# Node features to rows, layer norm, router and choice of two experts as one phase; tile ranges packed into one word

## What was changed

A new phase, `gnn_to_experts`, replaces `add_transposed`, `norm_transpose` and `route` of layer 0. It is written out tile by tile: TensorE turns features back, VectorE adds and takes statistics, ScalarE takes roots in six groups of tiles and normalizes, TensorE turns the rows again and computes the router for pairs of tiles. The normalized features overwrite `nf`. The first four expert matrices are loaded during this phase. `expert_mlp` is now a phase of its own, converts the first matrix before the features, and splits the gates after the features on VectorE. In `adjacency`, a tile's range is one packed word: four registers are read for four tiles, and each engine unpacks with register operations.

```diff
-            ranges = sb(ctx, "ranges", [1, NRANGE, 3], I32)
+            ranges = sb(ctx, "ranges", [1, NRANGE], I32)
...
-            phase(add_transposed, "gnn", sems, bank, sb, ident, x_rows, nf)
...
-            xt = sb(ctx, "xt", [128, KD, NP])
-            phase(norm_transpose, "n1", sems, sb, x_rows, ident, eps_t, bank, xt, False)
-            phase(expert_mlp, A, sems, sb, bank, xt, x_rows, ident, gate_dram, gate_parts_dram)
+            gates = sb(ctx, "gates", [RT, NT, 8])
+            raw = [sb(ctx, f"raw{b}", [128, KD, D]) for b in range(4)]
+            raw_in = [nc.alloc_semaphore(name=f"e0_raw_in_{b}") for b in range(4)]
+            phase(gnn_to_experts, A, sems, sb, bank, ident, eps_t, nf, x_rows, gates, raw, raw_in)
+            phase(expert_mlp, A, sems, sb, bank, nf, x_rows, ident, gate_dram, gate_parts_dram, gates, raw, raw_in)
...
-                then(nc.vector.tensor_scalar(range_i[:, 2:3], even[:, :], 1, None, ALU.arith_shift_right))
-                then(nc.vector.tensor_copy(last[:, :], range_i[:, 2:3]))
-                nc.vector.tensor_scalar(range_i[:, 2:3], last[:, :], 1.0, None, ALU.subtract).then_inc(tiles_done, 1)
-                nc.vector.tensor_copy(range_i[:, 0:1], first[:, :]).then_inc(tiles_done, 1)
-                nc.vector.scalar_tensor_tensor(out=range_i[:, 1:2], in0=last[:, :], scalar=2.0, in1=first[:, :],
-                                               op0=ALU.mult, op1=ALU.add).then_inc(tiles_done, 2)
+                then(nc.vector.tensor_scalar(even[:, :], even[:, :], 1, None, ALU.arith_shift_right))
+                then(nc.vector.tensor_scalar(last[:, :], even[:, :], 1.0, float(1 << PACK_BITS), ALU.subtract, ALU.mult))
+                nc.vector.tensor_tensor(range_i[:, :], last[:, :], first[:, :], ALU.add).then_inc(tiles_done, 1)
...
-            at = [[eng.alloc_register(f"a_range{b}_{k}_{tag}") for k in range(AHEAD * 3)] for b in range(2)]
-            turns = eng.alloc_register(f"a_turns_{tag}")
+            at = [[eng.alloc_register(f"a_range{b}_{k}_{tag}") for k in range(AHEAD)] for b in range(2)]
+            turns, first, past = (eng.alloc_register(f"a_{n}_{tag}") for n in ("turns", "first", "past"))
...
-                eng.reg_load(at[t // AHEAD % 2], ranges[0:1, t:t + AHEAD, :].rearrange("p t k -> p (t k)"))
-
-        def tile_range(eng, at, t):
-            regs = at[t // AHEAD % 2][t % AHEAD * 3:]
-            return (eng.snap(regs[0], min_val=0, max_val=NCH - 1), eng.snap(regs[1], min_val=SPAN, max_val=NCH + SPAN - 1))
+                eng.reg_load(at[t // AHEAD % 2], ranges[0:1, t:t + AHEAD])
+
+        def tile_range(eng, at, first, past, t):
+            packed = at[t // AHEAD % 2][t % AHEAD]
+            eng.reg_alu(first, packed, (1 << PACK_BITS) - 1, ALU.bitwise_and)
+            eng.reg_alu(past, packed, PACK_BITS, ALU.arith_shift_right)
+            eng.reg_alu(past, past, 2, ALU.mult)
+            eng.reg_add(past, past, first)
+            begin_at = eng.snap(first, min_val=0, max_val=NCH - 1)
+            return begin_at, eng.snap(past, min_val=SPAN - 2, max_val=NCH + SPAN - 3) + 2
...
-                        act.reg_add(turns, turns, ranges_at[t // AHEAD % 2][t % AHEAD * 3 + 2])
+                        act.reg_alu(rounds, ranges_at[t // AHEAD % 2][t % AHEAD], PACK_BITS, ALU.arith_shift_right)
+                        act.reg_add(turns, turns, rounds)
...
+def gnn_to_experts(nc, A, sems, sb, bank, ident, eps_t, nf, x_rows, gates, raw, raw_in):
+
+    (w_in, b2_zero, back, added, stat_done, aggr_done, std_done, rstd_done, shift_done, normed, turned, copied, hid_mm, hid_done,
+     lg_mm, step, ex_done, iota_done, top_done) = sems(*("j_" + s for s in (
+         "w_in b2_zero back added stat aggr std rstd shift normed turned copied hid_mm hid lg_mm step exp iota top").split()))
+    count = E0
+    groups = [(0, 2), (2, 5), (5, 10), (10, 15), (15, 20), (20, 25)]
+    group_of = [i for i, (a, b) in enumerate(groups) for t in range(a, b)]
+    pairs = [(t, min(t + 2, NT)) for t in range(0, NT, 2)]
...
+        xn = sb(ctx, "xn", [RT, 4, D])
+        rh = sb(ctx, "rh", [128, 2, 2 * RT])
...
+        p_back, p_turn, p_hid, p_lg = bank[0:3], bank[3:5], bank[5:7], bank[7]
...
+                sp.wait_ge(b2_zero, START + 1)
+                sp.dma_start(b2[:, 0:count], A["L0_ffn_router_b2"].rearrange("(o n) -> o n", o=1).broadcast_to((RT, count)))\
+                  .then_inc(w_in, 16)
+                for m in range(4):
+                    sp.dma_start(raw[m][:, :, :], A[EXPERT_W[m % 3]][m // 3].rearrange("(k p) n -> p k n", p=128)).then_inc(raw_in[m], 16)
...
+                def backs(a, b):
+                    for t in range(a, b):
+                        pe.wait_ge(added, START + t - 2)
+                        for k in range(KD):
+                            ins = nc.tensor.transpose(p_back[t % 3][0:RT, k * 128:(k + 1) * 128], nf[:, k, t * RT:(t + 1) * RT], ident[:, :])
+                        ins.then_inc(back, 1)
+                def hidden(n):
+                    a, b = pairs[n]
+                    pe.wait_ge(copied, START + b)
+                    pe.wait_ge(hid_done, START + n - 1)
+                    for k in range(KD):
+                        ins = nc.tensor.matmul(p_hid[n % 2][:, 0:(b - a) * RT], w1[:, k, :], nf[:, k, a * RT:b * RT],
+                                               start=(k == 0), stop=(k == KD - 1))
+                    ins.then_inc(hid_mm, 1)
+                def logits(n):
+                    a, b = pairs[n]
+                    pe.wait_ge(hid_done, START + n + 1)
+                    for t in range(a, b):
+                        ins = nc.tensor.matmul(p_lg[0:RT, t * 8:t * 8 + 8], rh[:, n % 2, (t - a) * RT:(t - a + 1) * RT], w2[:, :],
+                                               start=True, stop=True)
+                given = 0
+                for t in range(NT):
+                    ahead = min(NT, t + 8)
+                    backs(given, ahead)
+                    given = max(given, ahead)
+                    pe.wait_ge(normed, START + t + 1)
+                    pe.wait_ge(copied, START + t - 1)
+                    for k in range(KD):
+                        ins = nc.tensor.transpose(p_turn[t % 2][:, k * RT:(k + 1) * RT], xn[:, t % 4, k * 128:(k + 1) * 128], ident[0:RT, 0:RT])
+                    ins.then_inc(turned, 1)
+                    if t == 0:
+                        pe.wait_ge(w_in, START + 64)
+                    if t > 1 and t % 2 == 0:
+                        hidden(t // 2 - 1)
+                    if t > 2 and t % 2 == 1:
+                        logits(t // 2 - 1)
+                hidden(len(pairs) - 1)
+                logits(len(pairs) - 2)
+                logits(len(pairs) - 1)
+                def roots(i):
+                    a, b = groups[i]
+                    act.wait_ge(aggr_done, START + b)
+                    nc.scalar.activation(std[:, a:b], mean_var[:, a:b, 1], ACT.Sqrt, bias=eps_t[0:RT, :], scale=1.0).then_inc(std_done, 1)
+                def norm(t):
+                    act.wait_ge(shift_done, START + group_of[t] + 1)
+                    act.wait_ge(turned, START + t - 3)
+                    nc.scalar.activation(xn[:, t % 4, :], x_rows[:, t, :], ACT.Identity, bias=shift[:, t:t + 1], scale=rstd[:, t:t + 1])\
+                      .then_inc(normed, 1)
+                def copy(t):
+                    act.wait_ge(turned, START + t + 1)
+                    nc.scalar.activation(nf[:, :, t * RT:(t + 1) * RT], p_turn[t % 2][:, 0:KD * RT].rearrange("p (k r) -> p k r", k=KD),
+                                         ACT.Copy).then_inc(copied, 1)
+                def relu(n):
+                    a, b = pairs[n]
+                    act.wait_ge(hid_mm, START + n + 1)
+                    act.wait_ge(lg_mm, START + n - 1)
+                    nc.scalar.activation(rh[:, n % 2, 0:(b - a) * RT], p_hid[n % 2][:, 0:(b - a) * RT], ACT.Relu, bias=b1[:, :], scale=1.0)\
+                      .then_inc(hid_done, 1)
+                roots(0)
+                for t in range(NT):
+                    norm(t)
+                    if t > 0:
+                        copy(t - 1)
+                    if t > 2 and t % 2 == 1:
+                        relu(t // 2 - 1)
+                    i = group_of[t]
+                    if t == groups[i][1] - 1 and i + 1 < len(groups):
+                        roots(i + 1)
+                copy(NT - 1)
+                relu(len(pairs) - 2)
+                relu(len(pairs) - 1)
...
+                lasts = [b - 1 for a, b in groups]
+                for s in range(NT + 5):
+                    if s < NT:
+                        dve.wait_ge(back, START + s + 1)
+                        nc.vector.tensor_tensor(x_rows[:, s, :], x_rows[:, s, :], p_back[s % 3][0:RT, 0:D], ALU.add).then_inc(added, 1)
+                    if s - 3 in lasts:
+                        i = lasts.index(s - 3)
+                        a, b = groups[i]
```

(129 more changed lines are left out.)

47 lines of the change are left out of this document (11 added, 36 removed).

## What the kernel has to compute

```python
xn = _layernorm(x)
x = x + gnn(xn, src, dst) + mix(xn)          # layer 0, graph and mixing
f = _layernorm(x)                            # layer 0, experts
rh = relu(f @ router_w1 + router_b1)         # 256 -> 128
p = softmax(rh @ router_w2 + router_b2)      # six experts
top_w, top_i = top_k(p, 2)
g = softmax(top_w)
h1 = relu(f @ expert_w1[e] + expert_b1[e])   # for every e
h2 = relu(h1 @ expert_w2[e] + expert_b2[e])
x = x + sum over the two chosen e of g * (h2 @ expert_w3[e] + expert_b3[e])
```

## Baseline

| | before |
|---|---|
| median of 3 runs | 4079.98 us |
| profiled execution, its own time | 4109.47 us |
| its span in the trace | 4107.8 us |
| PE busy | 3704.8 us (90%) |
| DVE busy | 2543.8 us (62%) |
| ACT busy | 1506.4 us (37%) |
| 2191.00 to 2232.00 us | PE busy 16.98, DVE 30.89, granted clock 0.67 |
| 2232.00 to 2272.20 us | PE busy 19.86, DVE 11.08, granted clock 0.75 |
| 2272.20 to 2600.00 us | PE busy 313.70, DVE 188.81, granted clock 0.99 |
| 52.00 to 325.00 us (adjacency) | PE busy 242.68, DVE 208.47, granted clock 0.99 |

### One profiled run, no edit

The page is one execution under the profiler, slowest core; times in us unless marked ns, Lnnn a source line. Parts: engine busy times, 40 slices in busy tenths (PEclk is TensorE's granted clock), DMA queues, the critical chain, the costliest instruction groups (busy, mean ns, idle before and its releaser), DMA issues. The chain is left out here.

```text
span 4107.8 us, 61228 instructions
## 1 busy us (share of the span) xinstructions
PE 3704.8 (90%) x18969; PEld 3083.2 (75%) x18969; DVE 2543.8 (62%) x5087; ACT 1506.4 (37%) x3540; POOL 770.4 (19%) x612
## 2 busy tenths in 40 slices
PE   5987789999999999999996899697999999779995
PEld 2554469889899898998995788455888888758884
DVE  7775855565655655555554655545777776577664
ACT  0362211121211211112111444245777776135552
POOL 0000000000000000000000300005777775012221
PEclk9998989999999999999998999898999999779997
DMA  1352122222222222222220211002333332511113
GB/s 41 63 112 53 47 78 85 88 67 85 73 84 84 68 89 76 75 87 73 80 83 2 82 31 30 27 26 75 89 88 88 89 89 64 184 35 36 37 36 111
DMA packets 297738, 288.57 MB, mean 70 GB/s; under 512 B 101483, under 2 KB 272846, under 8 KB 296805
## 3 DMA queue, kind: packets, MB, share of 16 engines
q1 hardware_dynamic: 233867, 208.29, 17.0%
q0 software_dynamic: 56576, 66.41, 6.3%
q10 hardware_dynamic: 7002, 10.15, 0.7%
HBM read 241.89 MB, written 42.47 MB: 69 GB/s over the span
## 5 line engine op out<-in xcount | busy, mean ns | idle before, releaser
L896 PE MATMUL bank<-a_wide,parts 125*128 125x448 f32 x4200 | 872.8, 367 | 0.0
L896 PEld LDWEIGHTS bank<-a_wide,parts 125*128 125x128 f32 x4200 | 785.7, 188 | 78.3 <-issue 9.8
L2109 POOL DMA_INDIRECT rows<-h_dram,src_t x400 | 507.6, 1269 | 140.8 <-issue 100.6
L2225 ACT ACTIVATE hot<-eq,ea 125x80 f32<-125x80 f32 x1600 | 413.5, 352 | 0.0
L856 POOL TENSOR_TENSOR nf_g<-nf,nf_g 128x896 fp32r<-128x896 f32 x42 | 94.5, 2250 | 1533.1 <-ACT nf_g L1056 1533.1
L964 DVE CAST a_wide<-a_cols 125x2240 fp32r<-125x2240 bf16 x210 | 274.4, 1323 | 142.0 <-PE bank L896 142.0
L905 PE MATMUL bank<-nf_g,whh 128*128 128x448 f32 x1512 | 340.4, 369 | 0.0
L905 PE MATMUL bank<-msg,wc 128*128 128x448 f32 x1512 | 339.8, 369 | 0.0
L2151 PEld LDWEIGHTS bank<-prod,hot 125*80 125x80 f32 x2400 | 294.9, 150 | 54.4 <-issue 1.0
L2151 PE MATMUL bank<-prod,hot 125*80 125x128 f32 x2400 | 328.6, 273 | 0.3 <-issue 0.2
L905 PEld LDWEIGHTS bank<-msg,wc 128*128 128x128 f32 x1512 | 284.3, 188 | 28.2
(11 more groups left out here) (415 smaller groups left out, 5845.3 us busy)
## 6 DMA issues: line engine op xcount, KB each, us to landing
a_cols<-a_dram SPq DMA_DIRECT2D x210, 546.9 KB
a_dram<-a_cols SPq DMA_DIRECT2D x15, 1250.0 KB, 9.1
w<-in_w SPq DMA_DIRECT2D x4, 2728.0 KB
deg_bc<-deg_dram SPq DMA_DIRECT2D x42, 224.0 KB, 6.1
gate_bc<-gate_dram SPq DMA_DIRECT2D x42, 224.0 KB, 3.2
rows<-h_dram,src_t POOLq DMA_INDIRECT x400
y<-y_rows SPq DMA_DIRECT2D x12, 512.0 KB, 14.0
w<-in_w SPq DMA_DIRECT2D x5, 1024.0 KB
```

The source lines that it names most:

```text
L896: ins = nc.tensor.matmul(p_msg[f][:, 0:GW], parts[0:SPB, m, c * HB + k, f * 128:(f + 1) * 128], a_wide[u % 2][0:SPB, k, :], start=(c == 0 ...
L2109: nc.gpsimd.indirect_dma_start(out=rows[n % ITC][:, :], out_offset=None, in_=h_dram, in_offset=bass.IndirectOffsetOnAxis(ap=src_t[:, n:n + ...
L2225: ins = nc.scalar.activation(hot[:, q % 2, j, m, :], eq[:, q % 2, j, :], ACT.Copy, scale=ea4[:, q * UC + j, m:m + 1])
```

## A guess before measuring

No engine is full; a serial chain behind barriers sets the end. Saving 29, less 3 for a barrier, plus 3 for an earlier first product, less 1, gives 28; adjacency adds 3: 4079.98 - 31 gives 4049 us, range 4036 to 4064.

## Timing with the edit

About level: a run takes 0.41% less time than it did.

| | before | after |
|---|---|---|
| median of 5 runs | 4079.29 us | 4062.32 us |
| lowest to highest | 4075.95 to 4081.76 | 4058.72 to 4062.61 |
| ratio, 95% interval | | 0.9959, 0.9948 to 0.9971 |
| profiled execution, its own time | 4109.47 us | 4058.72 us |
| its span | 4107.8 us | 4057.0 us |

The kernel is 17.0 us faster; the interval of the ratio allows 11.8 to 21.2 us. The two profiled executions differ by 50.7 us, three times the gain. So only stages are compared here, and the total comes from the timed runs.

The account below looks back on a forecast made before the run.

Parts of the forecast that it names:

- the chain on the path: Around the router: adding, normalizing, turning and routing run one after another behind barriers, 68.0 us, on the path setting the end.
- 39 us for that stretch: First addition of rows to last logits: 39 us instead of 68.0, saving 29.
- 25 tiles at 0.95 us: New phase: VectorE 0.86 us a tile, ScalarE 0.34 us each; at 0.95 us a tile, 25 tiles take 24 us.
- The 15 us for filling and round trips: New phase: 15 us more for filling, the end, and an engine loop costing about 2 us per group of five.
- ScalarE's normalization and copy at 0.34 us each: New phase: per tile, ScalarE does a normalization and a copy of about 0.34 us each, plus part of a relu.
- Three us for the new barrier: Before the experts: a new barrier costs 3 us, as gaps of 1.80 and 3.52 us suggest.
- The first expert product: Experts: matrix already loaded and gates split after the features start the first product about 3 us earlier.
- 2.7 us given back where 1 was forecast: Experts: of the about 3 us won at the first product, later gates give back 1 us.
- The packed ranges, forecast 3 us faster: Adjacency: reading four registers instead of twelve saves 8 us, unpacking takes back 5; that saves 3 us.
- the unpacking, 5 us taken from no row: Adjacency: unpacking the packed ranges takes back 5 us of the 8 us saved by smaller reads.
- where 8 were forecast: Adjacency, VectorE: reading four registers may save 0.4 us in each of 20 gaps, 8 us.
- The feared way to be slower: Adjacency, TensorE's queue: unpacking costs 0.50 us on 79 tiles, 39.5 us, giving 4091 us; slower by over 0.2%: chance 0.03.

## Review

### Why the prediction was right in direction and too high in gain

The forecast was 4049 us, a gain of 31, with a range of 4036 to 4064; measured was 4062.32 us, a gain of 17.0. That is 1.7 us inside the upper end of the range. The direction and the chain on the path were forecast rightly. The size was not, and nearly all errors of size fell on the same side.

**What the gain is.** The chain of adding, normalizing, turning and routing was on the path, as forecast. From the first turn to the logits it took 68.5 us and takes 47.5 us. With all additions done first in the merged phase it takes 54.7 us, and the kernel gains 9.2 us instead of 17.0: so 13.8 us came from one written-out phase without barriers inside and without the router's loop of five tiles, which no run separates, and 7.2 us go with overlapping the additions and statistics with the rest.

**The step that failed: 39 us for that stretch; 47.2 us were measured.** It was summed as 25 tiles at 0.95 us, from VectorE's 0.86 us a tile and ScalarE's guessed 0.34 us for a normalization, plus 15 us of filling and round trips. TensorE was left out of the pace. At full clock it passes two tiles every 2.53 us, 1.27 us a tile and not 0.95, and over 25 tiles that is 8 us. This is the main cause of the missing gain, 8 of 14 us. Moving ScalarE's normalization to VectorE cut ScalarE's busy time from 29.46 to 18.10 us and left those 2.53 us as they were. With half of the router's hidden product left out, a pair of tiles took 2.21 us at full clock. Of the 2.53 us, 2.25 are TensorE's own steps and 0.28 are a wait for ScalarE's relu. TensorE's busy time in the stretch before, 36.85 us, did not rule out 39: what showed the limit is the time of its steps for a pair, one behind the other.

**The clock in it.** The phase starts behind a barrier, and in the kernel after TensorE's first two-tile hidden product took 1.91 us (1.2 GHz) and a later one 1.03 us (2.4 GHz). By the granted clock of 0.84 TensorE ran at half clock for about 15 of the 47.5 us. In the run with the old tile ranges, where the phase is the same program, the granted clock was 0.92, which makes 7 us at half clock, and the phase took 45.3 us. With half of the hidden product left out it was 0.64, about 35 of 49.0 us at half clock, and the phase got longer, not shorter; that the smaller product lowered the clock is not shown, as one execution stands for each. The Trainium skill, "TensorE: Matmul & The Clock Gate", section "What's actually happening", says that the throttled state is the default and that activity releases it; the granted clock agrees, 0.50 in the 7.8 us of barrier ahead of the phase and 0.84 in the phase.

**The 15 us for filling and round trips** held as a sum: 47.2 less 25 tiles at 1.27 us leaves 15.5 us. The round trip was put at about 2 us a group; in the kernel after TensorE waits 1.61 us for the first normalized tile of a group, three times, and 6.5 us in all for normalized tiles. Turning features back 13 tiles ahead instead of 8 did not remove it: VectorE then waited 17.5 us for ScalarE's roots, and the phase stayed at 47.5 us. With the roots taken earlier and the normalization on VectorE, one wait of 3.0 us for a normalized tile was left and the phase took 45.2 us, at a granted clock of 0.81. What a phase without any round trip would take, no run shows.

**ScalarE's normalization and copy at 0.34 us each** were nearly right. That figure is a spacing of starts, and by spacing they take about 0.50 and 0.27 us, together 0.77 where 0.69 was forecast. A single normalization lasts 0.593 us and a copy 0.373 us, as neighbours overlap. The Trainium skill, "ScalarE: Activation LUTs", section "What ACT_TABLE_LOAD costs", gives 186 ns + 0.833 ns per element and about 93 ns for each operand that is a column of values; an estimate from it for 256 elements with scale and bias so given is 585 ns, and the trace agrees with 593 ns.

**The borders of the phase.** Three us for the new barrier was more than it cost: from the logits to the gates turned it takes 13.5 us and took 11.9. The first expert product starts 3.3 us sooner after that, forecast 3. Ahead of the phase 2.2 us more pass than before, 7.8 where it was 5.6, which the sum did not have. In the run with the old tile ranges this gap was 6.1 us and in the five other experiments 8.0 to 8.6 us; what sets it stayed open. From the first to the last expert product 335.1 us pass where 332.4 did, 2.7 us given back where 1 was forecast. In the first 19.4 us of it TensorE did 61 matmuls at a granted clock of 0.76, where it had done 72 at 0.91; at 0.367 us each, eleven matmuls are 4.0 us, more than the 2.7. That the later matrices are asked for behind the later split of the gates may add to it: ScalarE waits 3.9 us for them. Neither was tried.

**The packed ranges, forecast 3 us faster,** lengthened the adjacency instead: 278.8 us where it was 274.8 us in the traces, though the stage starts 1.4 us sooner. Of these 4.0 us, 2.4 are borne out by all eight traces. From the first matmul to the ninth store of the matrix it took 201.9 us with the old ranges before, 202.0 us with the old ranges put back, and 204.3 to 204.5 us in all six kernels with packed ranges. With the old ranges put back the whole kernel took 4062.29 us, at the ratio of 0.9959 that the packed one has. Its trace has other waits in the rest of the stage, 3.9 us for marks' inputs and 3.3 us for stores, and the interval of 5 us to either side could not show the difference. The other 1.6 us rest on the one trace before. The term of the sum that was mis-sized is the unpacking, 5 us taken from no row. On TensorE's queue the smaller reads save 10.7 us and unpacking costs 11.0 us; on VectorE's they save 10.0 us, where 8 were forecast, and unpacking costs 0.174 us on each of 79 tiles, 13.7 us. The feared way to be slower, 0.50 us a tile for unpacking on TensorE's queue, did not come in that size: it is 0.14 us. How such queue times become 2.4 us of the stage stays open.

**The account of the traces.** Of the forecast gain of 31 us, 8 were lost in the phase, 5.6 in the adjacency (3 forecast as gain, 2.6 lost with its earlier start), 2.2 ahead of the phase and 1.7 in the experts; 1.4 came back at the new barrier and 0.3 at the first product. That leaves 15.2 us, where the timed runs gave 17.0, with 11.8 to 21.2 allowed.

### What to carry to other kernels

Before summing what overlap brings, lay out each engine's steps for one tile one behind the other, TensorE's too, even where it looks idle half the time: the longest such row sets the pace. The busy time of a stretch is only a rough floor for TensorE, as it moves with the clock: the same 202 matmuls were busy for 35.4 us at a granted clock of 0.92 and, in another order, for 46.0 us at 0.73. Work taken off TensorE in a short stretch behind a barrier may bring nothing when its clock stays at half. One profiled execution may be 30 us off in a stage that the change doesn't touch, so take durations per stage from it and totals from timed runs. And when two versions of a long stage end alike, compare them at the same instruction on the way: that showed 2.4 us here that the totals hid.

### What the runs showed of the hardware that was not expected

- A read of registers from SBUF took 0.34 us for four and 0.87 us for twelve on TensorE's queue, about 0.07 us for each further one; the longest were 0.96 and 2.72 us.
- The same phase, the same instructions, ran at a granted clock of 0.84 in one execution and 0.92 in another, and took 47.5 and 45.3 us. With 26 matmuls fewer in the router, TensorE's busy time in the phase was 40.89 us at a granted clock of 0.64, against 38.76 us at 0.84.
- The untouched edge convolution lasted 739.9 us in one execution and 709.3 to 709.9 us in seven others.
